# Where a transformer kernel makes the high and low parts of its second layer's weights

### What does this kernel compute?

```python
x = x + tanh(g_xattn) * xattn(layernorm(x), ctx, ctx, mask)
y = layernorm(x)
for l in range(2):                       # the two layers; each has weights of its own
    q, k, v = split(shift_token(y) @ wqkv[l])        # 8 heads of 64
    q, k = rotary(l2norm(q) * qs[l], l2norm(k) * ks[l])
    y = y + local_attention(q, k, v) @ wo[l]         # windows of 128, own and previous
    a, g = split(layernorm(shift_token(y)) @ w1[l] + b1[l])
    y = y + (a * gelu(g)) @ w2[l] + b2[l]
x = x + tanh(g_ffn) * y
```

### What does the change do?

Step NB-1 leaves the loop and is written out. The high parts of wqkv are now copied by ACT at the very end of step 7, and their low parts are made by DVE (thirds 0 and 2) and POOL (third 1). The high part of wo is copied in step 8 ahead of the first exponential, its low part by POOL at the end of step 8. The parts of w1 move out of the attention of step 8 into its tail, ahead of those of w2. Since two engines now count one semaphore up, each low part first waits for the one before it.

```diff
--- before.py
+++ after.py
@@ -259,8 +259,9 @@
 
             step(0, 0, None)
             step(1, 0, 0)
-            with eng.Fori(2, NB) as s:
+            with eng.Fori(2, NB - 1) as s:
                 step(s, 0, 0)
+            step(NB - 1, 0, 0)
             step(NB, 1, 0)
             with eng.Fori(NB + 1, STEPS - 1) as s:
                 step(s, 1, 1)
@@ -786,7 +787,10 @@
                 loaded, made = {"wa": (wa_in, wa_high), "wb": (wb_in, wb_high), "wc": (wc_in, wc_high)}[part]
                 act.wait_ge(loaded, 16 * {"wa": 2, "wb": WB_PARTS, "wc": 2}[part] * (l + 1))
                 if l and part == "wa":
-                    act.wait_ge(wo_mm, NB)
+                    if i < FIRST - 1:
+                        act.wait_ge(v_mm2, T * NB)
+                    else:
+                        act.wait_ge(wo_mm, NB)
                 if l and part == "wc":
                     act.wait_ge(dn_mm, NB)
                 if part == "wb":
@@ -934,9 +938,6 @@
                     wait(act, wo_mm, s)
                     A(oT[0][:, pair, :], bank(5 + pair % 2)[:, 0:S], ACT.Copy).then_inc(o_high, 1)
 
-                if isinstance(s, int) and s == NB:
-                    for i in range(FIRST):
-                        high_part(1, "wa", i)
                 def normalise_rows():
 
                     act.wait_ge(sh_mm, s)
@@ -986,6 +987,8 @@
                 if lf is not None:
                     high_u(4)
                     gelu(5)
+                if isinstance(s, int) and s == NB:
+                    high_part(1, "wa", FIRST - 1)
                 if isinstance(s, int) and s == 0:
                     high_part(0, "wb", 0)
                     high_part(0, "wb", 1)
@@ -999,16 +1002,18 @@
                         probs_T(h)
                         if h >= 3 and h % 2:
                             heads_out((h - 3) // 2)
-                        if isinstance(s, int) and s == NB and h in (3, 5):
-                            high_part(1, "wb", (h - 3) // 2)
                     if not (isinstance(s, int) and s == STEPS - 1):
                         evac_yT(s + 2)
                     heads_out(PAIRS - 1)
                 if isinstance(s, int) and s == 0:
                     normalise_mid(NB - 2)
+                if isinstance(s, int) and s == NB - 1:
+                    for i in range(FIRST - 1):
+                        high_part(1, "wa", i)
                 if isinstance(s, int) and s == NB:
-                    high_part(1, "wc", 0)
-                    high_part(1, "wc", 1)
+                    for part in ("wb", "wc"):
+                        for i in range(KC):
+                            high_part(1, part, i)
 
             run_steps(act, step)
 
@@ -1090,6 +1095,7 @@
             def low_part(l, part, i):
 
                 made, ready, n = {"wa": (wa_high, wa_low, FIRST), "wb": (wb_high, wb_low, KC)}[part]
+                wait(dve, ready, n * l + i)
                 full, high, low = pieces(l, part)[i]
                 dve.wait_ge(made, n * l + i + 1)
                 V.tensor_tensor(low, full, high.bitcast(F32), ALU.subtract).then_inc(ready, 1)
@@ -1250,9 +1256,6 @@
                                                ALU.mult, ALU.add).then_inc(res_done, 1)
 
                 start = isinstance(s, int) and s == 0
-                if isinstance(s, int) and s == NB:
-                    for i in range(FIRST):
-                        low_part(1, "wa", i)
                 if F:
                     row_statistics()
                 if A:
@@ -1314,8 +1317,6 @@
                             mid_statistics(NB - 2)
                         if h >= 4 and h % 2 == 0:
                             low_oT((h - 4) // 2)
-                            if isinstance(s, int) and s == NB:
-                                low_part(1, "wb", (h - 4) // 2)
                     if start:
                         context(NB - 1)
                     low_oT(PAIRS - 2)
@@ -1325,6 +1326,10 @@
                     low_oT(PAIRS - 1)
                     if not (isinstance(s, int) and s == STEPS - 1):
                         low_yT(s + 2)
+                    if isinstance(s, int) and s == NB - 1:
+                        low_part(1, "wa", 0)
+                    if isinstance(s, int) and s == NB:
+                        low_part(1, "wb", 0)
                     if start:
                         add_context(NB - 1)
                         mid_statistics(NB - 1)
@@ -1334,6 +1339,10 @@
                     wait(dve, hn_done, s)
                     wait(dve, xb_done, s)
                     V.tensor_tensor(x1[:], halves(2), y_res[:], ALU.add).then_inc(x1_done, 1)
+                if isinstance(s, int) and s == NB - 1:
+                    low_part(1, "wa", 2)
+                if isinstance(s, int) and s == NB:
+                    low_part(1, "wb", 1)
 
             run_steps(dve, step)
 
@@ -1373,6 +1382,7 @@
 
                 made, ready, n = {"wa": (wa_high, wa_low, FIRST), "wc": (wc_high, wc_low, 2)}[part]
                 full, high, low = pieces(l, part)[i]
+                wait(pool, ready, n * l + i)
                 pool.wait_ge(made, n * l + i + 1)
                 G.tensor_tensor(low, full, high.bitcast(F32), ALU.subtract).then_inc(ready, 1)
 
@@ -1526,7 +1536,10 @@
                                         ALU.subtract, ALU.mult).then_inc(y_last_done, 1)
                 if isinstance(s, int) and s == 1:
                     scale_w1(1)
+                if isinstance(s, int) and s == NB - 1:
+                    low_part(1, "wa", 1)
                 if isinstance(s, int) and s == NB:
+                    low_part(1, "wa", 3)
                     low_part(1, "wc", 0)
                     low_part(1, "wc", 1)
 
```

### What did one profiled run look like?

How to read it: one execution, slowest core, us unless ns; L and a number is a source line. 1 busy time by engine, 2 the same in 40 slices (tenths; PEclk the granted TensorE clock), 3 DMA queues, 4 the chain that set the end, 5 groups by cost and what they waited for, 6 DMA issues and landing times.

```text
span 772.1 us, 17016 instructions
## 1 busy us (share of the span) xinstructions
PE 719.2 (93%) x4952; PEld 598.0 (77%) x4952; DVE 499.8 (65%) x1426; ACT 493.7 (64%) x1321; POOL 457.2 (59%) x644
## 2 busy tenths in 40 slices
PE   4999899899999999999999889999999999999967
PEld 3888777587878787878787778878787878787846
DVE  1376773785858585858585867767676767676732
ACT  2556633567676767575758686858575757585742
POOL 1467672596747475757575466747474747474722
PEclk9999995899999999999999999999999999999998
DMA  5665460150000000000000001010101010101000
GB/s 146 225 185 150 116 208 8 56 186 16 27 17 27 14 27 14 27 14 27 14 27 14 28 2 55 2 54 0 54 0 54 0 54 0 54 0 42 2 28 14
DMA packets 32790, 38.41 MB, mean 50 GB/s; under 512 B 8476, under 2 KB 22896, under 8 KB 32752
## 3 DMA queue, kind: packets, MB, share of 16 engines
q1 hardware_dynamic: 32752, 37.95, 15.5%
HBM read 29.55 MB, written 8.39 MB: 49 GB/s over the span
## 4 chain that ended last, share of the span: by engine, by line
PE 66%; issue 11%; DVE 9%; ACT 6%; POOL 6%; DMA 1%; ACTq 0%; DVEq 0%; POOLq 0%; SPq 0%
PE ps L447 38%; PE ps L654 4%; PE ps L613 4%; PE ps L640 3%; POOL pr L1484 3%; PE ps L631 2%; PE ps L625 2%; PE ps L547 2%; ACT pr L924 2%; PE ps L658 1%; PE ps L440 1%; DVE hT_lo L1183 1%; DVE arena L1047 1%; DVE sm L1210 1%; DMA arena<-x 1%
## 5 line engine op out<-in xcount | busy, mean ns | idle before, releaser
L1484 POOL TENSOR_SCALAR pr<-pr,rl 128x128 f32<-128x128 f32 (+1 forms) x256 | 107.9, 434 | 91.1 <-DVE rl L1216 91.0
L924 ACT ACTIVATE pr<-sm,mn 128x128 f32<-128x128 f32 (+1 forms) x256 | 113.5, 448 | 9.9 <-DVE mn L1210 9.1
L447 PE MATMUL ps<-hT_hi,w_hi 128*128 128x256 f32 (+1 forms) x352 | 105.1, 299 | 3.5 <-DVE hT_lo L1183 1.4
L1210 DVE CUSTOM_DVE_ANT_0 sm<-ps,wmask 128x128 f32<-128x128 f32 (+1 forms) x256 | 80.2, 355 | 33.7 <-PE ps L631 31.1
L447 PE MATMUL ps<-hT_hi,w_lo 128*128 128x256 f32 (+1 forms) x352 | 99.5, 283 | 0.0
L447 PE MATMUL ps<-hT_lo,w_hi 128*128 128x256 f32 (+1 forms) x352 | 99.2, 282 | 0.0
L884 ACT ACTIVATE sqb<-ps 128x512 f32<-128x512 f32 x64 | 38.0, 596 | 93.2 <-PE ps L447 92.8
L1454 POOL TENSOR_TENSOR rn<-ss,nhalf 128x16 f32<-128x16 f32 x32 | 94.4, 2950 | 2.7
L447 PE MATMUL ps<-wqkv_hi,yT_hi 128*128 128x512 f32 x192 | 79.2, 413 | 4.0 <-DVE wqkv_lo L1095 2.6
L447 PE MATMUL ps<-wqkv_lo,yT_hi 128*128 128x512 f32 x192 | 76.4, 398 | 0.0
L447 PE MATMUL ps<-wqkv_hi,yT_lo 128*128 128x512 f32 x192 | 76.2, 397 | 0.0
(11 more groups left out here) (168 smaller groups left out, 2135.7 us busy)
## 6 DMA issues: line engine op xcount, KB each, us to landing
arena<-x SPq DMA_DIRECT2D x16, 256.0 KB, 2.9
ystream<-arena SPq DMA_DIRECT2D x16, 256.0 KB, 2.0
y_next<-ystream SPq DMA_DIRECT2D x16, 256.0 KB, 2.8
y_res<-ystream SPq DMA_DIRECT2D x16, 256.0 KB, 2.7
arena<-L_ffn_w SPq DMA_DIRECT2D x5, 640.0 KB, 4.7
arena<-ctx SPq DMA_DIRECT2D x8, 256.0 KB, 4.6
arena<-mask_BxSxS_ik SPq DMA_DIRECT2D x8, 256.0 KB, 3.4
xmid<-arena SPq DMA_DIRECT2D x8, 256.0 KB, 2.1
```

Of the source, the lines that this page charges most:

```text
L447: last = mm(out, lhsT(a), rhs(b), start=(start and i == 0), stop=(stop and i == 2))
L924: A(pr[:, h % NS, a:b], sm[:, h % NS, a:b], ACT.Exp, bias=mn[:, h, t:t + 1], scale=-1.0, accum_out=ls[:, h, t:t + 1]).then_inc(e_done, 1)
L1210: V.tensor_tensor_reduce(sm[:, h % NS, a:b], bank(h % SB)[:, a:b], wmask[:, a:b], 1.0, -NEG, ALU.add, ALU.min, mn[:, h, t:t + 1]).then_inc ...
L1484: G.tensor_scalar(pr[:, h % NS, a:b], pr[:, h % NS, a:b], rl[:, h, t:t + 1], 1.0, ALU.mult, ALU.mult).then_inc(pn_done, 1)
```

### How fast was the old version?

| | |
|---|---|
| median of 3 runs (lowest to highest) | 775.01 us (774.91 to 777.64) |
| profiled execution: time, span | 773.93 us, 772.1 us |
| PE busy | 719.2 us (93%) |
| DVE, ACT, POOL busy | 499.8, 493.7, 457.2 us |
| stretch 422.60 to 428.30 us (head of step 8): PE busy | 3.14 of 5.70 us, granted clock 1.00 |
| stretch 428.30 to 432.20 us: PE busy | 3.90 of 3.90 us, granted clock 0.56 |
| ACT's two copies of w1's pieces in step 8 | 1.37 us at 459.77, 1.38 us at 463.78 |

### What happened to the run time?

Change in run time: -0.24%.

| | before | after |
|---|---|---|
| median of 18 runs (lowest to highest) | 774.75 us (773.11 to 777.64) | 773.66 us (769.82 to 774.37) |
| ratio, 95% interval | | 0.9976 (0.9965 to 0.9987) |
| profiled execution: time, span | 773.93, 772.1 us | 772.45, 770.7 us |
| hT of step 7 to hT of step 8 | 43.12 us | 39.36 us |
| step 8 to 9 | 40.71 us | 43.13 us |

A forecast was written before the change was run, and what follows sets the result against it. The prediction took TensorE to bound the kernel on both sides of the layer boundary. Its terms, 5.6 - 0.8 - 1.2 - 0.6 - 0.2 = 2.8 us less, gave about 772.2 us, range 770.2 to 774.4 us.

The forecast's parts named there:

- TensorE's stop and slow clock at the head of step 8 would vanish: Step into the boundary: TensorE's idle time while ACT and DVE make wqkv's first third, and the slower clock after, removed: 4.0 us.
- Moving w1's copies out of the attention would give 1.6 us: Step after the boundary: w1's copies no longer come between the exponentials, a gain of 1.6 us.
- wo's copy ahead of the first exponential would cost 0.8 us: Step 8, where ACT has no slack: of the copy's 1.04 us, an estimated 0.8 us passes.
- The wait for wo's low part would cost 1.2 us: Step 8: POOL makes it only after its sum with b2, ending at 423.8; wo's product could start at 422.67: 1.2 us.
- DVE's late third piece of wqkv would cost 0.6 us: Row statistics of step 8: DVE's third piece follows POOL's, so DVE comes about 1 us late; 0.6 us reaches TensorE.
- Collisions of w1's and w2's parts in the tail would cost 0.2 us: Tail of step 8: small collisions of these parts, perhaps 0.2 us.

The follow-up runs named there:

- all three costs taken out: Against the changed kernel: wo's copy at the head of step 8, wo's and w2's low parts cut to one column; 770.93 us, ratio 0.9933.

### Why was the prediction right in its direction, and which step missed?

The forecast was 772.2 us (770.2 to 774.4), most likely within 0.5%; measured were 773.66 us, 0.24% faster. The gain forecast was 2.8 us, the gain measured 1.9 us (1.0 to 2.7 us by the interval of the ratio). Of it the two traces place 1.1 us in the steps that the change touches.

**Main cause.** Making wqkv's first pieces at the end of step 7 took 3.8 us off the step into the boundary (43.12 to 39.36 us from hT to hT, where an undisturbed step has 39.1). Of this, 2.4 us were given back in the next step (40.71 to 43.13 us) and 0.3 us in the one after it (39.07 to 39.33 us). With the copy of wo back at the head of step 8, and wo's and w2's low parts cut to one column, step 8 took 39.46 us instead of 43.13: those costs are 3.67 us of the 4.0 us by which it was over an undisturbed step. The largest, 1.8 us, is that DVE and POOL stood still for one another while they made the low parts of w1 and w2: with w2's cut to one column step 8 took 41.33 us.

**TensorE's stop and slow clock at the head of step 8 would vanish (4.0 us).** Right, but for 0.3 us that stayed. Before, TensorE was busy 3.14 of 5.70 us, and then ran at a granted clock of 0.56 for the next 3.90 us; that is mostly the lower of its two levels, 1.2 GHz instead of 2.4 GHz. After, the first projection follows the product with wo at once, with the clock at 1.00.

**Moving w1's copies out of the attention would give 1.6 us.** Right in what it removes. Before, TensorE stopped for 2.40 us ahead of the transposes at 463.93, behind w1's copy on ACT and its low part on DVE; after, the stop at that place was 0.51 us. With w1's parts put back amid the heads, all else as changed, it was 2.49 us and step 8 took 45.67 us instead of 43.13. These 2.54 us hold more than that stop: wo's low part then ran into DVE's low part of w1, took POOL 3.73 us instead of 2.36 and had TensorE wait for 2.12 us, after which the clock fell; against that, the stop of 1.59 us ahead of hn was gone.

**wo's copy ahead of the first exponential would cost 0.8 us.** About right. TensorE idled for 1.05 us ahead of the first transpose of the probabilities; with the copy at the head of the step this was gone and step 8 was 0.64 us shorter.

**The wait for wo's low part would cost 1.2 us.** The size of the wait was right (1.21 us), its worth alone was not. (From the rows named it comes to 423.81 - 422.67 = 1.1 us; the forecast wrote 1.2.) With that low part cut to one column the wait was gone and step 8 took 43.15 us all the same, because the row norms of step 9 then became the stop, 2.55 us ahead of their transposes instead of 1.59. The two stops hide one another: the second hangs on POOL's low parts of w2, and these on ACT's copies, which do not start sooner when wo does. Once the second stop is taken out too, the first does count: with all three costs taken out step 8 was 3.67 us shorter; w2's low parts alone were worth 1.80 of them and the copy 0.64, which leaves 1.2 us for wo's low part (a difference, which no run measured by itself).

**DVE's late third piece of wqkv would cost 0.6 us.** The mechanism was there: DVE waited 1.44 us for POOL's piece and began the statistics at 428.05, 1.2 us after the row shift (426.87). The step from hT of step 7 to hT of step 8 was only 0.3 us over an undisturbed one, and not all of that need be this. Whether DVE's lateness also caused some of the 0.4 us by which step 8 stayed too long with the other three costs taken out was not tried.

**Collisions of w1's and w2's parts in the tail would cost 0.2 us.** This is the step that missed: the term measured 1.8 us, or 1.5 us by the second way of taking it out. The prediction expected only small collisions, and not that one of the two engines stands still while the other works. DVE's second low part of w1, behind POOL's low part of w2, took 3.70 us instead of 1.60; the row statistics of step 9 began 2.2 us after the shift, and TensorE idled for 1.59 us ahead of the transposes of hn, the normalised rows. With w2's low parts cut to one column DVE's took 1.59 us and step 8 41.33 us. With w1's second low part cut instead, and w2's whole, step 8 took 41.68 us. So it is neither's length but the meeting.

The kernel before already showed such a meeting. DVE's two low parts of w1 have one size there, yet took 1.60 and 2.20 us: the second began while POOL made its sum with b2, and ended 1.47 us after POOL had (465.92). From its trace, DVE and POOL:

```profile
461.18 1.60 DVE L1095 TENSOR_TENSOR w_lo<-arena,w_hi 128x1386 fp32r<-128x1386 f32 x1 [0.76 <-ACT w_hi L797]
...
465.19 2.20 DVE L1095 TENSOR_TENSOR w_lo<-arena,w_hi 128x1386 fp32r<-128x1386 f32 x1 [0.82 <-ACT w_hi L797]
```
```profile
464.64 1.28 POOL L1506 TENSOR_TENSOR arena<-x,b_bc 128x512 f32<-128x512 f32 x1
```

The meeting is an exclusion and not a sharing. A one-column low part of w1 on DVE, begun 0.68 us after POOL's, took 2.27 us. Where, with wo's low part cut, DVE's full piece began first (467.22 against 467.55), it took 1.59 us and POOL's pair 4.89 instead of 3.75. The Trainium skill, page "SBUF — State Buffer", section "SBUF: two separate sides", says the same: the port pair that DVE and GpSimd share is an exclusive lock, held for a whole instruction by whichever starts first, and a DVE operation with two SBUF inputs takes it against a GpSimd operation that reads SBUF. The traces agree (2.27 us for the one column, 4.89 instead of 3.75 us for POOL's pair). They fit the condition of two SBUF inputs too: DVE's low part of the heads, with one input in PSUM, took its usual 0.42 us at 462.87 while POOL made wo's low part in its usual 2.36 us.

**Terms together.** The prediction's costs summed to 2.8 us. Against an undisturbed step of 39.1 us the traces have 0.3 us in the step into the boundary, 4.0 in step 8 and 0.2 in step 9, 4.5 us in all; 5.6 - 4.5 = 1.1 us is what was gained between the hT copies. The missed term of 1.8 instead of 0.2 us explains most of the difference to 2.8 us. By these steps alone the gain is under half of the forecast. That the whole kernel's 1.9 us came nearer is luck: no step here accounts for the other 0.8 us, and the interval from 1.0 to 2.7 us holds both.

### What carries over to other kernels?

Before work is spread over DVE and POOL, look whether DVE's instructions have two operands in SBUF and POOL's read SBUF as well: here such instructions waited for each other whole, so that their times added up, and the order in which they started decided which engine was late. A row that is longer than its like of the same size, beside a row of the other engine, is the sign of it. In an idle slot, count not only the slot's length but what stands next in the queue of the engine; here the row statistics paid. And when one of two stops in a row is taken away, read the next one: the wait ahead of wo was worth nothing by itself.

### Not expected of the hardware

A DVE instruction on one column took 2.27 us, since POOL was amid an instruction of its own. A row's duration holds such standing still; only the same row beside an idle POOL (1.60 us) shows it.

TensorE's clock fell after some stops and not after others, and not by the length of the stop alone. After the idle 2.55 us that stood ahead of hn without wo's low part, and after the 2.12 us ahead of wo with w1 amid the heads, the granted clock was 0.57 and 0.53 in the next 3.4 and 3.5 us, mostly the 1.2 GHz level. Views by stretch of these two runs:

```profile
474.00:476.60 2.60, 0.05 (x2) 0.05 (x1) 0.88 (x2) 1.67 (x5) 2.28 (x4) 0.91 0.00 0
476.60:480.00 3.40, 3.40 (x12) 2.89 (x13) 1.67 (x3) 2.95 (x5) 2.88 (x3) 0.57 0.00 0
```
```profile
465.30:467.50 2.20, 0.10 (x2) 0.01 (x1) 1.76 (x4) 2.00 (x4) 2.20 (x2) 0.97 0.22 84
467.50:471.00 3.50, 3.48 (x17) 3.50 (x18) 0.00 (x0) 0.26 (x1) 3.42 (x2) 0.53 0.06 22
```

But after the stop of 2.49 us amid the heads, in the same execution as the second of these, the clock stayed at 1.00 until the next stop, and in the kernel before it fell to 0.56 after 2.56 us of idling (at 428.30) and stayed at 1.00 after 2.40 us (at 463.93). With w1 amid the heads, and in the kernel before:

```profile
459.20:461.70 2.50, 0.05 (x1) 0.00 (x0) 1.66 (x4) 2.50 (x11) 0.84 (x3) 1.00 0.00 0
461.70:463.20 1.50, 1.46 (x13) 0.98 (x14) 0.60 (x2) 1.50 (x2) 1.50 (x3) 1.00 0.00 0
463.20:465.30 2.10, 2.10 (x20) 1.65 (x19) 2.10 (x2) 1.44 (x4) 2.10 (x2) 1.00 0.00 0
```
```profile
463.93:467.00 3.07, 3.07 (x27) 2.35 (x29) 2.24 (x2) 2.54 (x5) 2.00 (x3) 1.00 0.00 0
```

After the change's own stops of 1.21 and 1.59 us the profiled execution kept a clock of 1.00. Whether its other executions did is open: their mean clocks lie between 0.972 and 0.979, with no trace to tell where they differ.
